# A two-FFN block with attention between: loads reordered over two queues, fillers redistributed, a new order of all steps

**Profile.** One profiled execution on the slowest core, in us unless ns is written; L12 is line 12 of the kernel. 1 busy time (PEld: TensorE's weight loads), 2 busy tenths in 40 slices (PEclk: granted clock), 3 DMA queues, 4 the chain that ended last, 5 costly groups with the idle time before them and its releaser, 6 DMA issues.

```text
span 91.3 us, 2021 instructions; the slowest of 8 cores (88.5 to 91.3 us)
## 1 busy us (share of the span) xinstructions
PE 79.4 (87%) x580; PEld 73.6 (81%) x580; DVE 74.8 (82%) x296; ACT 56.5 (62%) x159; POOL 38.5 (42%) x90
## 2 busy tenths in 40 slices
PE   2957999999999999998799896999989976699840
PEld 2946999999999998997568786899859965599640
DVE  0254784999589999999999899999999997965991
ACT  6013684676886699789829889397954491146300
POOL 6340428102770397058885358842830365010000
PEclk9999999999999999999999999999999999999999
DMA  1789200000000000000000000000010010001001
GB/s 45 146 252 315 101 2 0 0 4 7 0 0 4 0 7 0 4 0 0 4 0 7 0 0 0 0 0 0 29 36 0 0 36 29 0 0 57 7 0 57
DMA packets 3179, 2.62 MB, mean 29 GB/s; under 512 B 304, under 2 KB 2784, under 8 KB 3168
## 3 DMA queue, kind: packets, MB, share of 16 engines
q1 hardware_dynamic: 2688, 2.23, 8.0%
q10 hardware_dynamic: 480, 0.26, 1.7%
HBM read 1.96 MB, written 0.52 MB: 27 GB/s over the span
## 4 chain that ended last, share of the span: by engine, by line
PE 30%; DVE 24%; POOL 18%; issue 15%; ACT 6%; DMA 3%; DVEq 0%; POOLq 0%
PE O L879 10%; DVE OUT L702 9%; PE Z L853 5%; POOL XA L445 4%; PE Z L857 4%; PE Z L854 4%; POOL fold L431 4%; DMA X<-x 3%; POOL rstd L410 3%; PE TR L818 3%; POOL rstd_L L410 2%; DVE X L702 2%; DVE comb L666 2%; DVE XB L677 1%; POOL X1B L450 1%
## 5 line engine op out<-in xcount | busy, mean ns | idle before, releaser
L879 PE MATMUL O<-w_f,H 128*128 128x128 f32 x252 | 33.9, 279 | 2.7 <-ACT S L496 1.5
L879 PEld LDWEIGHTS O<-w_f,H 128*128 128x128 f32 x252 | 30.9, 193 | 4.4 <-issue 4.2
L534 ACT ACTIVATE H<-Z,pack 128x256 f32<-128x256 f32 x64 | 26.4, 476 | 10.8 <-PE Z L857 10.8
L853 PE MATMUL Z<-y_hi,w_hi 128*128 128x256 f32 x64 | 21.0, 328 | 0.5 <-ACT y_hi L519 0.5
L857 PE MATMUL Z<-y_lo,w_hi 128*128 128x256 f32 x64 | 19.3, 301 | 0.0
L854 PE MATMUL Z<-y_hi,w_lo 128*128 128x256 f32 x64 | 18.9, 296 | 0.0
L853 PEld LDWEIGHTS Z<-y_hi,w_hi 128*128 128x128 f32 x64 | 13.2, 206 | 1.6 <-ACT y_hi L519 1.5
L857 PEld LDWEIGHTS Z<-y_lo,w_hi 128*128 128x128 f32 x64 | 13.1, 205 | 0.4 <-DVE y_lo L631 0.4
L854 PEld LDWEIGHTS Z<-y_hi,w_lo 128*128 128x128 f32 x64 | 13.2, 207 | 0.0
L702 DVE SCALAR_TENSOR_TENSOR OUT<-O,comb,OUT 128x128 f32<-128x128 f32 x42 | 12.6, 344 | 0.6
L702 DVE SCALAR_TENSOR_TENSOR X<-O,comb,X 128x128 f32<-128x128 f32 x36 | 10.3, 342 | 0.2
(11 more groups left out here) (100 smaller groups left out, 141.9 us busy)
## 6 DMA issues: line engine op xcount, KB each, us to landing
w_f<-w SPq DMA_DIRECT2D x1, 512.0 KB, 8.0
out<-OUT SPq DMA_DIRECT2D x8, 64.0 KB, 1.6
X<-x SPq DMA_DIRECT2D x3, 128.0 KB, 7.8
w_f<-w SPq DMA_DIRECT2D x2, 128.0 KB, 6.0
w_f<-w SPq DMA_DIRECT2D x1, 256.0 KB, 7.1
att_T<-att_w SPq DMA_DIRECT2D x1, 256.0 KB, 7.3
X<-x ACTq DMA_DIRECT2D x1, 128.0 KB, 6.7
pack<-packed ACTq DMA_DIRECT2D x1, 78.5 KB, 3.0
```

Of the source, the lines that this page charges most:

```text
L534: last = nc.scalar.activation(h_slot(j)[:, toks(k)], z_bank(j)[:, toks(k)], ACT.Relu, bias=b1_col[:, e:e + 1])
L853: nc.tensor.matmul(z, w1_hi[:, e], y_hi[f][:, toks(u)], start=True, stop=False)
L879: last = nc.tensor.matmul(out_bank(j, c)[:, at:at + P], h_slot(j)[:, at:at + P], w2_f[:, PAIR * p + k], start=True, stop=True)
```

**Old kernel.**

| what | value |
|---|---|
| time, median of 3 runs (lowest to highest) | 95.27 us (94.0 to 96.47) |
| profiled execution: its own time; span of its slowest core | 93.19 us; 91.3 us (core 1) |
| spans of cores 0 to 7 | 89.9, 91.3, 91.0, 88.7, 88.7, 88.5, 88.6, 90.7 us |
| mean granted TensorE clock, cores 0 to 7 | 0.981, 1.000, 0.981, 1.000, 1.000, 0.991, 1.000, 0.981 |
| core 1, busy of 91.3 us: PE, DVE, ACT, POOL | 79.4, 74.8, 56.5, 38.5 us |
| core 1, DVE busy in 0:10, 10:20, 20:30, 30:40, 40:50 us | 3.55, 7.78, 8.42, 9.75, 10.00 us |
| core 1, DVE busy in 50:60, 60:70, 70:80, 80:92 us | 9.49, 9.65, 8.82, 7.29 us |
| start of the four sums (L702) of the first unit's last pair, in the chain of core 1, of core 5 | 21.48 us, 18.66 us |

**Computes.**

```python
def ffn(x):                                    # x: 1024 x 128 on each core
    scores = x @ gate_w + gate_b
    topk_s, topk_i = top_k(scores, 2)
    comb = zeros_like(scores).at[rows, topk_i].add(topk_s)
    h = maximum(einsum('nd,edh->neh', x, w1) + b1, 0.0)
    eo = einsum('neh,ehd->ned', h, w2) + b2    # all 8 experts
    return einsum('ne,ned->nd', comb, eo)

def attn(x):
    x_sh = shifted by one token (zero first)
    key, value = x*tmk + x_sh*(1-tmk), x*tmv + x_sh*(1-tmv)
    receptance = sigmoid(x*tmr + x_sh*(1-tmr))
    k, v, r = key @ Wk.T, value @ Wv.T, receptance @ Wr.T
    # scan over tokens: q = max(u+k_t, w); e1 = exp(-w-q); e2 = exp(u+k_t-q)
    #                   a = e1*a + e2*v_t; b = e1*b + e2; wkv_t = a/b
    return (wkv * r) @ Wo.T + bo

x = x + 0.5 * ffn(layernorm(x))
x = x + attn(layernorm(x))
x = x + 0.5 * ffn(layernorm(x))
```

**Patch.** The loads of the weights, the inputs and the parameters get a new order over the two queues: the first w1 piece goes first on ScalarE's queue, ahead of the packed parameters; w2 comes in two pieces, each with a semaphore of its own. The filler matmuls are 5 at the start and 1, 2, 1 and 1 after the first statistics, moments, reciprocal deviation and transpose, instead of 9 at the start. `SCALED` now names single experts, where before it named pairs; the values listed give the same eight pairs. Unit 3's first norm moves to ScalarE. The product `wkv` of unit 0 moves from VectorE to GpSimd (`wkvP`), that of unit 1 from GpSimd to VectorE (`wkv`). `ORDER` is a new list of the same steps.

```diff
@@ -25,39 +25,44 @@
 H_RING = 16
 FILLER = 3.0e38
 
-BUSY = {"ident": 9, "x": 0, "stats": 0, "moments": 0, "rstd": 0, "turn": 0}
-
-
-
-SCALED = (((), (1,), (0, 1), (0, 1)), ((0,), (0,), (0,), ()))
-
-NORM_ON_ACT = [('0', 1), ('0', 2), ('1', 0), ('1', 1), ('1', 2), ('L', 1), ('L', 2), ('L', 3)]
+BUSY = {'ident': 5, 'x': 0, 'stats': 1, 'moments': 2, 'rstd': 1, 'turn': 1}
+
+
+SYNC_LOADS = ('x.0', 'w1.11', 'w1.23', 'w2.01', 'w2.23', 'x.3', 'att')
+ACT_LOADS = ('w1.00', 'pack', 'x.1', 'x.2', 'b2')
+
+
+
+SCALED = (((), (2, 3), (0, 1, 2, 3), (0, 1, 2, 3)), ((0, 1), (0, 1), (0, 1), ()))
+
+NORM_ON_ACT = [('0', 1), ('0', 2), ('0', 3), ('1', 0), ('1', 1), ('1', 2), ('L', 1), ('L', 2), ('L', 3)]
 
 ORDER = """
-zero.1 zero.0 stat0.0 mom0.0 rstd0.0 vectors.0 gatew.0 norm0.0 w1hi.0 yT0.0 w1lo.0 hi0.0 lo0.0 up.0 w1hi.1 score0.0
-relu.0 w1lo.1 stat0.1 up.1 w1hi.3 mom0.1 w1hi.2 neg0.1 w1lo.3 rstd0.1 relu.1 w1lo.2 up.3 sc0.0 best0.0 up.2 comb0.0
-norm0.1 stat0.2 cs0.0 down.0 stat0.3 b2hi.0 mom0.3 relu.3 mom0.2 yT0.1 rstd0.3 wrh.0 cT0.0 b2lo.0 rsum.0 down.1
-hi0.1 rsumC.0 neg0.2 cC0.0 lo0.1 relu.2 rstd0.2 norm0.3 bias0.0 up.6 xb0.0 sum.0 score0.1 relu.6 up.5 norm0.2 sc0.1
...
+zero.0 zero.1 stat0.0 mom0.0 rstd0.0 gatew.0 w1hi.0 norm0.0 w1lo.0 yT0.0 vectors.0 hi0.0 lo0.0 up.0 w1hi.1 w1lo.1
+stat0.1 relu.0 up.1 mom0.1 w1hi.3 neg0.1 score0.0 rstd0.1 relu.1 w1lo.3 sc0.0 up.3 w1hi.2 best0.0 comb0.0 norm0.1
+down.0 w1lo.2 cs0.0 stat0.2 b2hi.0 stat0.3 cT0.0 yT0.1 cC0.0 up.2 b2lo.0 relu.3 mom0.3 neg0.3 bias0.0 wrh.0 rstd0.3
+hi0.1 down.1 xb0.0 relu.2 lo0.1 mom0.2 score0.1 neg0.2 sum.0 norm0.3 up.6 rstd0.2 up.7 sum.1 norm0.2 down.2 sc0.1
...
...
 """
 
 COLS = ("tmk", "tmv", "tmr", "u", "w")
@@ -82,14 +87,17 @@
 
         return j // (UNITS * PAIRS), j // PAIRS % UNITS, j % PAIRS
 
+    def halves(j):
+
+        f, u, p = split(j)
+        return [k for k in range(PAIR) if PAIR * p + k in SCALED[f][u]]
+
     def scaled(j):
-
-        f, u, p = split(j)
-        return p in SCALED[f][u]
+        return len(halves(j)) > 0
 
     def summed(f, u):
 
-        return [j for j in range((f * UNITS + u) * PAIRS, (f * UNITS + u + 1) * PAIRS) if not scaled(j)]
+        return [j for j in range((f * UNITS + u) * PAIRS, (f * UNITS + u + 1) * PAIRS) if len(halves(j)) < PAIR]
 
     def joined(f, u):
 
@@ -207,7 +215,7 @@
 
         x_in = [sem(f"x_in{u}") for u in range(UNITS)]
         w1_in = [sem(f"w1_in{p}") for p in range(PAIRS)]
-        w2_in = sem("w2_in")
+        w2_in = [sem(f"w2_in{p}") for p in range(PAIRS)]
         pack_in = sem("pack_in")
         b2_in = sem("b2_in")
         att_in = sem("att_in")
@@ -319,16 +327,28 @@
 
             f = split(j)[0]
             mine = [i for s, i in order if s == "sum" and split(i)[0] == f]
-            return PAIR * TILES * mine.index(j)
+            return sum(sum_steps(i) for i in mine[:mine.index(j)])
+
+        def sum_steps(j):
+            return TILES * (PAIR - len(halves(j)))
+
+        def s_free(j):
+
+            return (fold_made, nth("fold", j)) if len(halves(j)) == PAIR else (join_made, nth("join", j))
 
         def o_emptied(j):
-            if scaled(j):
-                return scaled_made, nth("wa", j)
-            return sum_step[split(j)[0]], sums(j) + PAIR * TILES
+
+            out = []
+            if halves(j):
+                out.append((scaled_made, nth("wa", j)))
+            if len(halves(j)) < PAIR:
+                out.append((sum_step[split(j)[0]], sums(j) + sum_steps(j)))
+            return out
 
         def ffn_made(f, u):
 
-            return sum_step[f], sums(summed(f, u)[-1]) + PAIR * TILES
+            j = summed(f, u)[-1]
+            return sum_step[f], sums(j) + sum_steps(j)
 
         EMPTIED_BY = {"y2": yT_made, "x2": x2_made, "rsumC": r_sum_made, "ev": ev_made, "wkvr": wkvr_made}
         for f in range(2):
@@ -358,22 +378,36 @@
                 if name in steps:
                     steps[name](i)
 
-        def load(queue, u):
-            queue.dma_start(X0[:, here(u)], x_t[:, here(u)]).then_inc(x_in[u], 16)
+        def load(queue, what):
+
+            name, _, which = what.partition(".")
+            if name == "x":
+                u = int(which)
+                queue.dma_start(X0[:, here(u)], x_t[:, here(u)]).then_inc(x_in[u], 16)
+            elif name in ("w1", "w2"):
+                a, b = int(which[0]), int(which[1])
+                part = slice(a * PAIR, (b + 1) * PAIR)
+                to, of, landed = {"w1": (w1_f, w1, w1_in), "w2": (w2_f, w2, w2_in)}[name]
+                queue.dma_start(to[:, part], of[:, part]).then_inc(landed[a], 16)
+            elif name == "pack":
+                queue.dma_start(pack[:], packed).then_inc(pack_in, 16)
+            elif name == "att":
+                queue.dma_start(att_T[:], att_w).then_inc(att_in, 16)
+            elif name == "b2":
+                queue.wait_ge(b2_zeroed, 1)
+                queue.dma_start(b2_f[0:SPLITS * TILES * E], b2).then_inc(b2_in, 16)
+
+        def piece(name, p):
+
+            parts = [w.partition(".")[2] for w in SYNC_LOADS + ACT_LOADS if w.startswith(name + ".")]
+            return [int(w[0]) for w in parts if int(w[0]) <= p <= int(w[1])][0]
 
         block = ctx.enter_context(nc.Block())
 
         @block.sync
         def _(sp):
-            load(sp, 0)
-            for lo, hi in ((0, 1), (1, 2), (2, 4)):
-                part = slice(lo * PAIR, hi * PAIR)
-                started = sp.dma_start(w1_f[:, part], w1[:, part])
-                started.then_inc(w1_in[lo], 16)
-            sp.dma_start(w2_f[:], w2).then_inc(w2_in, 16)
-            load(sp, 2)
-            load(sp, 3)
-            sp.dma_start(att_T[:], att_w).then_inc(att_in, 16)
+            for what in SYNC_LOADS:
+                load(sp, what)
 
             def store(u):
                 made, steps = ffn_made(1, u)
@@ -434,7 +468,11 @@
             def join_pair(j):
                 f, u, p = split(j)
                 n = joined(f, u).index(j)
-                pool.wait_ge(fold_made, nth("fold", j))
+                both = len(halves(j)) == PAIR
+                if both:
+                    pool.wait_ge(fold_made, nth("fold", j))
+                else:
+                    pool.wait_ge(scaled_made, nth("wa", j))
                 if n:
                     pool.wait_ge(join_made, nth("join", joined(f, u)[n - 1]))
                 elif f == 0:
@@ -442,7 +480,8 @@
                 else:
                     pool.wait_ge(x2_made, nth("x2", u))
                 onto = XA[f] if n else (X0, X2)[f]
-                nc.gpsimd.tensor_tensor(flat(XA[f][:, here(u)]), flat(onto[:, here(u)]), fold[:, s_slot(j)], ALU.add).then_inc(join_made, 1)
+                part = fold[:, s_slot(j)] if both else S[:, s_slot(j), halves(j)[0] * UNIT:(halves(j)[0] + 1) * UNIT]
+                nc.gpsimd.tensor_tensor(flat(XA[f][:, here(u)]), flat(onto[:, here(u)]), part, ALU.add).then_inc(join_made, 1)
 
             def add_bo(u):
                 pool.wait_ge(*ffn_made(0, u))
@@ -472,12 +511,11 @@
 
         @block.scalar
         def _(act):
+            load(act, ACT_LOADS[0])
             act.wait_ge(zeroed, 1)
             nc.scalar.activation(table_out[:], table_in[:], ACT.Exp)
-            act.dma_start(pack[:], packed).then_inc(pack_in, 16)
-            load(act, 1)
-            act.wait_ge(b2_zeroed, 1)
-            act.dma_start(b2_f[0:SPLITS * TILES * E], b2).then_inc(b2_in, 16)
+            for what in ACT_LOADS[1:]:
+                load(act, what)
 
             def b2_high(_):
                 act.wait_ge(b2_in, 16)
@@ -489,8 +527,8 @@
                 act.wait_ge(comb_made[f], nth(f"comb{f}", u))
                 act.wait_ge(down_done, nth("down", j))
                 if n >= S_RING:
-                    act.wait_ge(fold_made, nth("fold", s_uses[n - S_RING]))
-                for k in range(PAIR):
+                    act.wait_ge(*s_free(s_uses[n - S_RING]))
+                for k in halves(j):
                     for c in range(TILES):
                         at, e = k * UNIT + c * P, PAIR * p + k
                         last = nc.scalar.activation(S[:, n % S_RING, at:at + P], o_bank(j)[:, at:at + P], ACT.Copy,
@@ -498,7 +536,7 @@
                 last.then_inc(scaled_made, 1)
 
             def w1_high(p):
-                act.wait_ge(w1_in[min(p, 2)], 16)
+                act.wait_ge(w1_in[piece("w1", p)], 16)
                 nc.scalar.activation(w1_hi[:, PAIR * p:PAIR * (p + 1)], w1_f[:, PAIR * p:PAIR * (p + 1)],
                                      ACT.Copy).then_inc(w1_hi_made, 1)
 
@@ -690,15 +728,16 @@
                 if at == 0:
                     dve.wait_ge(comb_made[f], nth(f"comb{f}", u))
                     dve.wait_ge(xb_made[f], nth(f"xb{f}", u))
-                steps = [(k, c) for c in range(TILES) for k in range(PAIR)] if by_tile else [(k, c) for k in range(PAIR) for c in range(TILES)]
-                done_at = {c: sums(mine[at - 1]) + PAIR * TILES if at else 0 for c in range(TILES)}
```

(43 more changed lines are left out.)

**After the run.** Change in run time: +3.9%.

The changed kernel took 97.19 us (median of 4 runs, 96.6 to 98.94) against 95.11 us for the kernel before on the same chip: a ratio of 1.039, 95% interval 1.031 to 1.047. It is slower by about 3.7 us. The profiled execution took 96.65 us, its slowest core (6) 94.8 us.

A forecast was written before the change was run, and what follows sets the result against it. Loads, the chain to the first up projection and TensorE's clock bound the start until about 20 us, then a nearly full VectorE. 95.27 - 0.5 (loads) - 1.0 (clock) - 0.2 (rest) gave about 93.5 us, range 91.0 to 95.9.

The forecast's parts named there:

- Loads: At the start: earlier weights end core 5's 0.64 us wait, less 0.2 us for later parameters; net 0.5 us faster.
- Order of steps: After the start: norm off VectorE and wkv products traded give 0.4 us, of which the new order may lose 0.2.
- Fillers: Before the first up projection: spread filler matmuls and weights without a hole give the slowest core 1 us on average.
- The rival named in the prediction: Shorter first filler block delays the clock's rise, new order makes VectorE wait: 2.2 us lost, 97.5 us; slower given 0.16.

**Why the prediction was wrong.**

The forecast was 93.5 us, faster by 1.8 us; the kernel became slower by a ratio of 1.039, about 3.7 us. The sum had three terms, and none came out. The outcome has two causes that add up within the noise: the new loads cost 1.6 us and the new order of steps about 2.3 us.

- **Loads: forecast 0.5 us faster, measured 1.6 us slower.** With the new loads alone in the old kernel the ratio is 1.0166 (1.011 to 1.022). Two steps failed. The prediction read a wait of 0.64 us before the third up projection on core 5 as a wait for weights, which earlier loads would end. But these weights had landed at 7.8 us, and ScalarE took them up at 8.70 us because the ReLU ahead of them in its list began at 7.97 us. And it put the cost at 0.2 us, for the parameters, and nothing for the inputs, as if what starts at the same instant on the other queue cost nothing. The chain to the first up projection runs through the inputs on seven of the eight cores of the kernel before, and on one through the weights. The new lists bring the weights 1.2 us earlier, but make the first statistics of the inputs 1.26 us and the first norm 1.55 us later in the mean of the eight cores; with the old loads put back the norm begins at 5.50 us again (5.41 in the kernel before, 6.96 in the changed one). The parameters, cast at 6.43 us instead of 4.41 in the mean, add their wait on three cores. The Trainium skill, "DMA: Bandwidth & Descriptors", section "Issuing engines are not separate DMA queues", says that transfers from different issuing engines end up on the same 16 DMA engines and interleave there. The trace agrees as far as it goes: the weights and the inputs were issued at 0.72 and 0.73 us, and in the mean of the cores the inputs were used at 4.55 us instead of 3.29. That this piece of the weights alone delays the inputs is not shown: with the parameters issued in its place and it behind them, the parameters were cast at 4.92 us, but the inputs were used at 4.12 us, no earlier than in one other kernel with the new loads.
- **Order of steps: forecast 0.2 us faster together with the moved norm, measured about 2.3 us slower.** Putting the old order (with its norm and its wkv products) back takes the ratio from 1.039 to 1.015; and of two kernels that both have the new loads and the nine fillers, on one chip, the one with the new order took 97.47 us and the one with the old order 95.06. With the old loads the new order stands at 1.4 us, a difference that has no interval. The failed step is that the prediction counted which steps left VectorE and priced the places of all the others at 0.2 us. VectorE's total is the same (75.2 and 74.8 us), yet from the first unit's second norm to the last unit's attention output a core whose clock did not fall needs 53.4 us instead of 51.9: 0.9 us more of VectorE's work stands in that stretch and 0.6 us more waiting. Behind it 0.4 us come back. The traded wkv product is seen in one of these waits, 0.30 us. Its part, the norm's and that of the mere order were not run apart.
- **The clock in the order's loss, not foreseen.** The new order lets TensorE wait 1.4 us for a norm and 0.5 us for a product near 55 us. Behind this the granted clock fell to 0.50, the 1.2 GHz level, on 12 of 24 cores in three profiles with the new order. These took 54.7 to 55.9 us for the stretch just named, and the others 53.1 to 53.5; with the old order the clock fell there on none of 24. Filler matmuls in that stall removed the fall on all eight cores of one profile, at a cost of 0.1 to 0.2 us on cores that had not fallen. The time went to a ratio of 1.020 (1.006 to 1.033), which overlaps with the changed kernel's 1.031 to 1.047. The Trainium skill, "TensorE: Matmul & The Clock Gate", section "HAM oscillation — how this bites in real kernels", tells of a like pattern: a wait of TensorE between bursts brings the clock down and the next burst starts slow. The runs here agree in part, with 0.65 and 0.50 granted right behind the stall on half of the cores and no fall on the other half. How much of the 2.3 us the falls make is not shown: the slowest core of eight sets the time, and in the changed kernel's profile the two slowest had another fall, at 82 us, which one core of the kernel before has at 78 us.
- **Fillers: forecast 1.0 us faster, measured no difference.** With the nine fillers back in one block the ratio is 1.039 as well (1.030 to 1.048); with the new loads and the old order it is 1.015 with the split fillers and 1.017 with the nine. The step that failed is the price: the difference between cores with an early and a late rise of the clock, 2.8 us in the trace before, was credited to the split of the fillers by a third, on no row that shows one following from the other. Of the 2.8 us, 0.9 stood already at the first norm (5.99 us on core 1, 5.10 on core 5). And the clock at the start follows the loads: in the first 20 us TensorE is at the lower level for 6.0 us in the kernel before and for 6.1 us with the split fillers and the old loads, in the mean of the cores, and for 9.6 to 11.2 us with the new loads, whichever the fillers. So the new loads also keep TensorE at the lower level for longer.
- **The rival named in the prediction**, slower by 2.2 us to 97.5 us, came near the measured 97.19 us, in part by luck. It had one of its two parts right: the new order, which alone costs about 2.3 us. Its other part, a later rise of the clock, did come, but with the new loads and not with the shorter block of fillers; and the loads' own delay it did not have.

What stays open is which of the new loads, or the issue of two at the same instant, delays the inputs, and how the order's 1.5 us on a core whose clock did not fall divides among its steps.

**What to carry to other kernels.**

Before a load is moved ahead, find what the first compute step waits for, through the in-order list of its engine as well: here the weights came 1.2 us earlier and the norm 1.55 us later. Read also whether the step that is to be sped up waits for the load at all: here it waited for its engine's earlier step. A new order of steps that leaves every engine's total nearly alone can still cost 2.4%, so read the stretch that it changes on one core whose clock did not fall, and look for new waits of TensorE that follow one another closely. If such a stall cannot be ordered away, a few filler matmuls into a bank that is about to be overwritten are worth a run.

**What was not expected of the hardware.**

Two waits of TensorE, 1.38 and 0.52 us with 0.44 us of matmuls between them, were enough that the granted clock fell to 0.50 on half of the cores (12 of 24 in three profiles), while the other half passed the same stall at 1.00. After a single wait it fell more rarely: after one of 1.0 us near 26 us in the same kernels on no core of 24, and after one of 1.47 us near 78 us with the old order on one of 24. With seven fillers in the stall, 1.28 us and 0.61 us of matmuls, it fell there on none of the eight cores of one profile.
